# Two small-head attention stages of a four-layer decoder: projections two sequences ahead, and 128-row score products

## The chip, the cores and the metric

The kernel runs on one core of a Trainium2 chip. The metric is device time in microseconds (us), from the first instruction to the last as the host's runs give it. Three runs of the kernel before took 2227.37, 2227.56 and 2228.8 us; the median is 2227.56 us. The profiled execution took 2229.75 us, 2.2 us above that median, and its span (first to last recorded instruction) is 2227.9 us.

The engines are PE (TensorE: matmuls and transposes, with PEld its weight loads), DVE (VectorE), ACT (ScalarE), POOL (GpSimd) and SP (which issues DMAs). Each has its own instruction stream, executed in order; semaphores tie the streams together.

## The reference, cut to what matters

Four decoder layers, each of self-attention, cross-attention and a feed-forward part, act on `x` of 8 sequences, 128 tokens, 256 features: twelve stages, each `x = x + f(layernorm(x))`. The stages that the change touches are three.

```python
# stage 1 (layer 0 cross-attention) and, causal and without biases, stage 3 (layer 1 self-attention)
q = X @ Wq.T + bq;  k = enc @ Wk.T + bk;  v = enc @ Wv.T + bv      # 32 query heads in 8 groups of 4, head size 8
scores = einsum('bgrqd,bgkd->bgrqk', q, k) / sqrt(8)               # masked with -inf
out = einsum('bgrqk,bgkd->bgrqd', softmax(scores), v).reshape(...) @ Wo.T + bo
# stage 10 (layer 3 cross-attention): attention between channels, 8 heads of 16 tokens
qk = einsum('bdm,bdn->bmn', qh, kh) * scale;  ret = einsum('bmn,bcn->bcm', softmax(qk), vh)
```

Stage 2, which follows stage 1, is a feed-forward part that builds one-hot matrices from an index list; stage 4 follows stage 3.

## The kernel before

The twelve stages run one after the other on all engines: a stage begins on an engine when the DVE has counted the stage before as done. Only loads, and a few pieces of work that are written ahead of that wait (`pool_scatter`, L1201 to L1206: 16 POOL instructions that build a one-hot matrix for stage 2), run across a boundary. Nothing is reordered by a scheduler: each engine executes the code in the order in which its function writes it.

Stages 1 and 3 are written by `pe_heads`, `dve_heads`, `act_heads` and `pool_heads`; one call of each is one stage. A sequence `b` is cut into four units `u = 4b + p` of eight heads. The steps of one unit are:

- scores (L739, L743 on PE): the mask is put into two PSUM banks by bf16 products with the identity, and two f32 products of 512 columns add the scores of four heads each. Their contraction runs over a strip of 32 partitions, which holds one group's queries `QB` and its padded keys `KP`; the two products of a unit use two neighbouring strips.
- maxima (L700, DVE, 128x1024), eight exponentials with their sums (L869, ACT), eight transposes of the probabilities into PSUM (L689, PE), and the copy of these 1024 columns to SBUF (L705, DVE).
- the products with the values (`mix`, L756), for two units at once, 128x32 weights in four column groups.

Once per sequence come the projection of queries and keys (`project_qk`, L719), its copies (L797 to L803, DVE), the padded keys (L892, POOL, two instructions of 128x512), the projection of the values (`project_v`, L727) and four small copies (L812, L814), the reciprocal of the 32 sums spread over 256 columns (L820, DVE), its transposes (L695) and copy (L709, ACT), the division (L827), the output projection (L764) and the residual sum (L834). PE issues, for each unit, transposes(u), scores(u+2) and then one of these extra steps: after p = 0 `mix(b-1, 1)` and the transposed sums, after p = 1 `project_qk(b+1)`, after p = 2 `output(b-1)` and `mix(b, 0)`, after p = 3 `project_v(b+1)`.

Stage 10 (`pe_chan` and its fellows) has the same cycle with four heads of 256 columns to a unit; its strips (L905) stay as they are in the change. There DVE makes all 32 copies (L705), and four reciprocals at the end of a sequence (L953).

In stage 2 the DVE line L1216 scales an 8x64 table, PE transposes it (L1278) and multiplies it out (L1281), and DVE applies the result (L1224); the layer norm of stage 2 comes after that.

Of the kernel before, what the change touches and what calls it, by code (L numbers as in the profile page):

```python
# [23 lines left out]
P = 128  # L24
B = 8
# [105 lines left out]
def build(nc, D, out, stages):  # L131
    ctx = ExitStack()
    with ctx:
# [50 lines left out]
        mix_ready = tally("mix_ready")  # L184
        mix_done = tally("mix_done")
# [484 lines left out]
        QB = work[:, 6656:6912].rearrange("p (c t) -> p c t", c=2)  # L670
        KB = work[:, 6912:7168].rearrange("p (c t) -> p c t", c=2)
        RS, RT_, ZT = work[:, 7168:7424], work[:, 7424:7680], work[:, 7680:7936].rearrange("p (c t) -> p c t", c=2)
        nmaxp = [work[:, 7936 + 8 * r:7944 + 8 * r] for r in range(2)]
        sumsp = [work[:, 7952 + 32 * r:7984 + 32 * r] for r in range(2)]
# [5 lines left out]
        VX = [v.rearrange("p (g j n) -> p g j n", g=8, j=4) for v in (arena_a[:, 15360:16384], work[:, 2048:3072])]  # L680
# [11 lines left out]
        def pe_sums_turned(b):  # L692
            pe.wait_ge(recip_ready.sem, recip_ready.at(b + 1))
# [16 lines left out]

        def pe_heads(s, c):
            def project_qk(b):
                pe.wait_ge(xnt_done.sem, xnt_done.at(b + 1))
                pe.wait_ge(aux_done.sem, aux_done.at(b - 1))
# [8 lines left out]
            def project_v(b):  # L723
                pe.wait_ge(proj_done.sem, proj_done.at(3 * b + 2))
                src = ctxT if c.cross else xnT
# [5 lines left out]
            def scores(u):  # L731
# [15 lines left out]
            def mix(b, half):  # L747
# [5 lines left out]
                for j in range(4):  # L753
                    for q in range(4):
                        pt = PTH[(2 * half + q // 2) % 4]
                        last = pe.matmul(MX[32 * q:32 * q + 32, half * P:(half + 1) * P], VX[b % 2][:, 4 * half + q, j, :],  # L756
# [12 lines left out]
            project_v(0)  # L769
            scores(0)  # L770
            scores(1)
            for u in range(NU):
# [13 lines left out]
                if p == 3 and b + 1 < B:  # L786
                    project_v(b + 1)
# [4 lines left out]
        def dve_heads(s, c):  # L792
            def copy_qk(b):
                dve.wait_ge(proj_ready.sem, proj_ready.at(2 * b + 1))
                bank = PJQ[:, 0:512].rearrange("p (n c t) -> p n c t", n=2, c=2)
                if c.bq is None:
                    dve.tensor_scalar(QB, bank[:, 0, :, :], c.scale, None, ALU.mult).then_inc(proj_done.sem, 1)  # L797
                    dve.tensor_copy(KB, bank[:, 1, :, :]).then_inc(proj_done.sem, 1)
                else:
                    for m in range(2):  # L800
                        last = dve.tensor_scalar(QB[:, m, :], bank[:, 0, m, :], c.bq[:, m:m + 1], c.scale, ALU.add, ALU.mult)
# [4 lines left out]
            def copy_v(b):  # L806
                dve.wait_ge(proj_ready.sem, proj_ready.at(2 * b + 2))
                bank = PJQ[:, 0:64].rearrange("p (g d) -> p g d", g=8)
                for j in range(4):
                    out_ = VX[b % 2][:, :, j, 8 * j:8 * j + 8]  # L810
                    if c.bv is None:
                        last = dve.tensor_copy(out_, bank)  # L812
                    else:
                        last = dve.tensor_tensor(out_, bank, c.bv.rearrange("p (g d) -> p g d", g=8), ALU.add)  # L814
                last.then_inc(proj_done.sem, 1)

            def invert_sums(b):
                dve.wait_ge(exp_done.sem, exp_done.at(4 * b + 4))
                dve.wait_ge(aux_ready.sem, aux_ready.at(b))
                dve.reciprocal(RS.rearrange("p (h d) -> p h d", h=32), sumsp[b % 2].unsqueeze(2).to_broadcast([P, 32, 8])  # L820
                               ).then_inc(recip_ready.sem, 1)
# [19 lines left out]
            copy_v(0)  # L841
            dve_maxima(0, 8)
            dve_maxima(1, 8)
            for u in range(NU):
# [4 lines left out]
                if p == 1:  # L849
                    if b + 1 < B:  # L850
                        copy_qk(b + 1)
# [1911 lines left out]
```

## Time and profile before

| | |
|---|---|
| median of 3 runs | 2227.56 us |
| profiled execution, its span | 2229.75 us, 2227.9 us |
| PE busy | 1962.9 us, 88% of the span |
| DVE, ACT, POOL busy | 51%, 35%, 20% |
| stage 1 | about 329 to 499 us |
| stage 3 | about 650 to 816 us |
| stage 10 | about 1893 to 2012 us |

The shares of busy time are averages over twelve stages with different limits. For this change one reads the three stages by themselves: first the busy time of each engine in one sequence, then the order of PE's instructions with the waits in brackets, and then, engine by engine, what those waits wait for. In a row of the timeline the first number is the start in us, the second the time covered, and `[0.34 <-DVE ...]` the idle time before it and what ended it.

### The profile page before, as it was taken

What the parts mean: (1) busy time and instruction counts of PE and PEld (TensorE: products, weight loads), DVE (VectorE), ACT (ScalarE), POOL (GpSimd) and SP (SyncE); (2) the same over time, 40 slices, a digit from 0 to 9 for tenths busy, and PEclk for the clock granted to TensorE, in tenths of its full rate; (3) what the DMA queues carried; (4) which work ended last, traced back from release to release, by engine and by line L of the source; (5) the groups of instructions that cost most, each with busy time, mean ns of one, the idle gap of its engine ahead of it and who ended that gap; (6) DMA issues with size and microseconds to landing.
All of it is one profiled execution on the core that took longest, in us unless ns stands there. A gap on an engine that the chain in (4) does not pass through costs nothing.

```text
span 2227.9 us, 34312 instructions
## 1 busy us (share of the span) xinstructions
PE 1962.9 (88%) x11619; PEld 1539.5 (69%) x11629; DVE 1127.5 (51%) x2109; ACT 779.2 (35%) x2860; POOL 446.4 (20%) x454
## 2 busy tenths in 40 slices
PE   7999988877988876997999989999869976788997
PEld 6999975544655553655888868889759963555674
DVE  4444546765236755553555544444440115895443
ACT  2222226664126652322455532222213322563221
POOL 0111131132001101110343311111002210111772
PEclk9999988997999987998999999999969996798999
DMA  9000000000020000103000030000035536000333
GB/s 305 0 0 0 0 27 19 1 1 1 0 97 1 2 1 29 43 14 151 1 0 0 0 151 1 0 0 0 1 130 175 188 119 198 4 1 24 98 102 114
DMA packets 38327, 111.39 MB, mean 50 GB/s; under 512 B 7214, under 2 KB 20726, under 8 KB 32118
## 3 DMA queue, kind: packets, MB, share of 16 engines
q1 hardware_dynamic: 31494, 91.54, 11.9%
q0 software_dynamic: 6720, 18.36, 2.6%
q8 instruction: 69, 1.13, 0.2%
q14 instruction: 44, 0.36, 0.1%
HBM read 97.56 MB, written 12.32 MB: 49 GB/s over the span
## 4 chain that ended last, share of the span: by engine, by line
PE 51%; DVE 7%; issue 3%; ACT 1%; POOL 1%; DMA 0%; DVEq 0%; POOLq 0%; SPq 0%; ACTq 0%
PE bank L419 8%; PE bank L476 5%; PE bank L1403 5%; PE bank L1556 4%; PE bank L1567 4%; PE bank L428 3%; PE bank L465 3%; PE bank L441 3%; PE bank L1903 3%; PE bank L1382 2%; PE bank L1920 2%; PE bank L1835 1%; PE bank L380 1%; PE bank L689 1%; DVE arena_b L705 1%
## 5 line engine op out<-in xcount | busy, mean ns | idle before, releaser
L419 PE MATMUL bank<-work,arena_a 128*128 128x256 f32 x1024 | 233.6, 381 | 2.1 <-ACT xnT L313 2.1
L373 POOL TENSOR_TENSOR work<-work,small 128x512 f32<-128x512 f32 x98 | 102.0, 1041 | 663.0 <-DVE small L367 663.0
L419 PEld LDWEIGHTS bank<-work,arena_a 128*128 128x128 f32 x1024 | 195.6, 191 | 29.7 <-ACT xnT L313 2.9
L869 ACT ACTIVATE work<-bank,work 128x128 f32<-128x128 f32 x512 | 180.1, 380 | 100.5 <-DVE work L700 100.4
L604 ACT ACTIVATE work<-bank 128x512 f32<-128x512 f32 x96 | 57.3, 597 | 397.6 <-PE bank L465 397.6
L361 ACT ACTIVATE work<-bank,small 128x128 f32<-128x128 f32 x392 | 138.7, 366 | 164.7 <-DVE small L354 164.7
L700 DVE TENSOR_REDUCE work<-bank 128x8 f32<-128x1024 f32 (+1 forms) x96 | 116.9, 1218 | 39.3 <-PE bank L743 36.7
L689 PE MATMUL bank<-ident,work 128*128 128x128 f32 x768 | 108.4, 287 | 26.5 <-ACT work L984 13.7
L476 PE MATMUL bank<-arena_a,work 128*128 128x256 f32 x512 | 127.3, 393 | 1.4 <-ACT work L604 1.4
L689 PEld LDWEIGHTS bank<-ident,work 128*128 128x128 f32 x768 | 88.3, 147 | 51.3 <-ACT work L984 21.6
L465 PE MATMUL bank<-work 128*128 128x128 f32 x768 | 106.7, 283 | 17.0 <-issue 14.0
L428 PE MATMUL bank<-arena_a,work 128*128 128x256 f32 x512 | 121.1, 379 | 0.0
L465 PEld LDWEIGHTS bank<-work 128*128 128x128 f32 x768 | 100.5, 196 | 26.4 <-issue 23.2
L1403 PE MATMUL bank<-xnT,arena_a 128*128 128x512 f32 x256 | 117.6, 603 | 0.6 <-ACT xnT L313 0.6
L869 ACT ACTIVATION_READ_ACCUMULATOR work<-bank,work 128x1 f32 x512 | 111.9, 219 | 0.0
L351 DVE TENSOR_REDUCE small<-bank 128x4 f32<-128x512 f32 x98 | 67.6, 690 | 86.2 <-PE bank L441 79.0
L326 PE MATMUL bank<-ident,work 128*128 128x128 f32 x144 | 33.7, 423 | 87.3 <-DVE work L301 87.1
L476 PEld LDWEIGHTS bank<-arena_a,work 128*128 128x128 f32 x512 | 94.4, 194 | 14.0 <-ACT work L604 2.0
L441 PE MATMUL bank<-work 128*128 128x128 f32 x768 | 102.1, 276 | 0.0
L441 PEld LDWEIGHTS bank<-work 128*128 128x128 f32 x768 | 99.6, 194 | 2.8
L428 PEld LDWEIGHTS bank<-arena_a,work 128*128 128x128 f32 x512 | 92.4, 190 | 10.0
L705 DVE COPY arena_a<-bank 128x1024 f32<-128x1024 f32 x64 | 77.3, 1207 | 37.4 <-PE bank L689 35.6
(356 smaller groups left out, 3869.6 us busy)
## 6 DMA issues: line engine op xcount, KB each, us to landing
arena_a<-in_fc SPq DMA_DIRECT2D x23, 1028.0 KB, 5.0
arena_b<-in_fc SPq DMA_DIRECT2D x8, 1024.0 KB, 13.3
arena_a<-pairs SPq DMA_DIRECT2D x24, 256.0 KB, 5.3
arena_a<-in_w13e SPq DMA_DIRECT2D x4, 1408.0 KB
arena_a<-in_codes SPq DMA_DIRECT2D x8, 384.0 KB, 3.2
arena_a<-in_scales SPq DMA_DIRECT2D x8, 384.0 KB, 3.7
arena_b<-in_w2e SPq DMA_DIRECT2D x2, 1408.0 KB
arena_a<-in_wq SPq DMA_DIRECT2D x4, 512.0 KB, 10.6
```

The costliest lines, as they stand in the source:

```text
L361: last = act.activation(PR[:, r, cols], SC[r][:, cols], ACT.Exp, bias=smax[:, r, j:j + 1], scale=scale, accum_out=(sums[:, r, j:j + 1] if ...
L373: pool.tensor_tensor(probs, probs, rsum[:, r, 0:nh].unsqueeze(2).to_broadcast([P, nh, w]), ALU.mult).then_inc(probs_ready.sem, 1)
L419: last = pe.matmul(PJ[n][:, j * nt:(j + 1) * nt], w[:, k, h * P:(h + 1) * P], v[:, k, :], start=(k == 0), stop=(k == DC - 1))
L428: last = pe.matmul(PJ[2][:, t * nv:(t + 1) * nv], src[:, k, t * P:(t + 1) * P], c.wv[:, k, g * nv:(g + 1) * nv], start=(k == 0), stop=(k = ...
L441: last = pe.matmul(SC[g % 2][:, j * P:(j + 1) * P], q[:, j, :], kk[:, 0 if c.gqa else j, :], start=not c.causal, stop=True, skip_group_che ...
L465: mm = pe.matmul(ZP[:, j * P:(j + 1) * P], vals, PT[:, j, :], start=True, stop=True)
L476: mm = pe.matmul(OP[:, t * DM:(t + 1) * DM], ZS[:, part:part + P], c.wo[:, c.nh * g + j, :], start=(j == 0), stop=(j == c.nh - 1))
L689: last = pe.transpose(TPP[:, j * P:(j + 1) * P], ring(u, j), ident[:, :])
L700: dve.tensor_reduce(nmaxp[u % 2][:, 0:n], SCP[u % 2].rearrange("p (j t) -> p j t", j=n), AX, ALU.max, negate=True).then_inc(max_ready.sem, 1)
L705: dve.tensor_copy(ring[u % 4], TPP).then_inc(probsT_done.sem, 1)
L869: last = act.activation(PRP[u % 2][:, j * P:(j + 1) * P], SCP[u % 2][:, j * P:(j + 1) * P], ACT.Exp, bias=nmaxp[u % 2][:, j:j + 1], scale=1.0,
L1403: last = pe.matmul(bank[:, :], c.up[r](g, f, k), xnT[:, k, h * 512:(h + 1) * 512], start=(k == 0), stop=(k == DC - 1))
```

## The change

In stages 1 and 3:

- The scores contract over all 128 partitions. POOL makes, beside the padded keys, four copies of the queries in which all but one strip is zero (`QMH`, with the 0/1 table `strips4`, one more small load), and the score product takes one such copy as weights and the padded keys of all strips as the moving operand. Queries, padded and masked operands are double-buffered (`QB`, `KPH`, `QMH`).
- Queries and keys are projected two sequences ahead: `project_qk(1)` before the first scores, then `project_qk(b+2)` after p = 3, and `project_v(b+1)` after p = 1.
- The four value copies become one, into a padded layout (`VX`), so that the two memsets at a stage's start cover 1280 instead of 1024 columns.
- The DVE inverts only the 32 sums, and POOL spreads them over 256 columns (`spread`), for each sequence after the next one's padded operands.
- The bias sum on POOL (L888) comes one sequence later.

In stage 10 the reciprocals are handled in the same way (16 sums, four POOL copies), and the last of four transposed copies of a sequence is made by ACT, after the exponentials of the unit that follows, instead of by DVE.

```diff
             def scores(u):
                 for i in range(2):
-                    rows = slice(32 * (2 * (u % 2) + i), 32 * (2 * (u % 2) + i) + 32)
-                    last = pe.matmul(SCP[u % 2][:, 512 * i:512 * (i + 1)], QB[rows, half, :], KP[rows, half, :],
+                    last = pe.matmul(SCP[u % 2][:, 512 * i:512 * (i + 1)], QMH[b % 2][:, half, 2 * (u % 2) + i, :],
+                                     KPH[b % 2][:, half, :],
                                      start=False, stop=True)
...
             project_v(0)
+            project_qk(1)
             scores(0)
...
                     mix(b - 1, 1)
+                    pe.wait_ge(proj_done.sem, proj_done.at(min(3 * b + 5, 3 * B)))
                     pe_sums_turned(b - 1)
                 if p == 1 and b + 1 < B:
-                    project_qk(b + 1)
+                    project_v(b + 1)
...
-                if p == 3 and b + 1 < B:
-                    project_v(b + 1)
+                if p == 3 and b + 2 < B:
+                    project_qk(b + 2)
...
+        def dve_invert_sums(b, n):
+            dve.wait_ge(exp_done.sem, exp_done.at(4 * b + 4))
+            dve.wait_ge(spread_sums.sem, spread_sums.at(b))
+            dve.reciprocal(inverse[:, 0:n], sumsp[b % 2][:, 0:n]).then_inc(recip_ready.sem, 1)
...
         def pool_heads(s, c):
+            def spread(b):
+                pool.wait_ge(recip_ready.sem, recip_ready.at(b + 1))
+                pool.wait_ge(aux_ready.sem, aux_ready.at(b))
+                pool.tensor_copy(RS.rearrange("p (h d) -> p h d", h=32), inverse.unsqueeze(2).to_broadcast([P, 32, 8])
+                                 ).then_inc(spread_sums.sem, 1)
...
                 for half in range(2):
                     pool.wait_ge(proj_done.sem, proj_done.at(3 * b + 2))
-                    pool.tensor_tensor(KP[:, half, :].rearrange("p (j t) -> p j t", j=4),
+                    pool.tensor_tensor(QMH[b % 2][:, half, :, :], QB[b % 2][:, half, :].unsqueeze(1).to_broadcast([P, 4, P]),
+                                       strips4[:, :].unsqueeze(2).to_broadcast([P, 4, P]), ALU.mult
+                                       ).then_inc(pool_own, G.up())
+                    pool.wait_ge(pool_own, G.now())
+                    pool.tensor_tensor(KPH[b % 2][:, half, :].rearrange("p (j t) -> p j t", j=4),
...
+                if b >= 1:
+                    spread(b - 1)
+            spread(B - 1)
...
         def dve_chan(s):
-                dve_copy_transposed(u, PTC)
+                if p < 3:
+                    dve_copy_transposed(u, PTC)
...
         def act_chan(s):
             for u in range(NU):
                 exps(u)
+                if u % 4 == 0 and u:
+                    copy_transposed(u - 1)
```

How the instructions stand before and after, at three places. First PE in stage 1 in the middle of a sequence, before: transposes (L689), mask (L739), scores (L743), then `mix`, the transposed sums, and `project_qk` after the next unit.

```order
L689 MATMUL bank<-ident,work 128x128 x8
L739 MATMUL bank<-mask,ident 128x512 x2
L743 MATMUL bank<-work 128x512 x2
L756 MATMUL bank<-arena_a 32x128 x16
L695 MATMUL bank<-ident,work 128x128 x2
L689 MATMUL bank<-ident,work 128x128 x8
L739 MATMUL bank<-mask,ident 128x512 x2
L743 MATMUL bank<-work 128x512 x2
L719 MATMUL bank<-xnT,arena_b 128x128 x4
L719 MATMUL bank<-ctxT,arena_b 128x128 x4
```

The same place after the change, with its line numbers: L694 are the transposes, L749 the mask, L752 the scores, L737 `project_v`.

```order
L694 MATMUL bank<-ident,work 128x128 x8
L749 MATMUL bank<-mask,ident 128x512 x2
L752 MATMUL bank<-work,arena_a 128x512 x2
L767 MATMUL bank<-arena_a,work 32x128 x16
L700 MATMUL bank<-ident,work 128x128 x2
L694 MATMUL bank<-ident,work 128x128 x8
L749 MATMUL bank<-mask,ident 128x512 x2
L752 MATMUL bank<-work,arena_a 128x512 x2
L737 MATMUL bank<-arena_b,ctxT 128x64 x2
```

The number of score products is the same, their weights come from `arena_a` (`QMH`), and the place of `project_qk` after p = 1 is taken by `project_v`.

Second, POOL at the end of stage 1 after the change: masked queries (L907), padded keys (L911), spread sums (L893), and then the 16 instructions of `pool_scatter` (L1238, before: L1205).

```order
L907 TENSOR_TENSOR arena_a<-work,strips 128x512
L911 TENSOR_TENSOR work<-work,heads 128x512
L907 TENSOR_TENSOR arena_a<-work,strips 128x512
L911 TENSOR_TENSOR work<-work,heads 128x512
L893 COPY work<-small 128x256 x2
L1238 TENSOR_SCALAR arena_b<-arena_b,small 128x256 x16
```

Before, the last padded keys (L892) stood directly ahead of L1205; now the two last spreads, which need the sums of sequences 6 and 7, stand between.

Third, ACT in stage 10 after the change: exponentials (L1001, four to a unit), the new copy (L994) and the copy of the turned sums (L714, before: L709).

```order
L994 ACTIVATE arena_b<-bank 128x1024
L1001 ACTIVATE work,small<-bank,small 128x256 x4
L714 ACTIVATE work<-bank 128x256
L1001 ACTIVATE work,small<-bank,small 128x256 x12
L994 ACTIVATE arena_b<-bank 128x1024
```

The copy of the fourth unit's probabilities stands behind the exponentials of the next sequence's first unit.

## Rows read from the trace of the kernel before

**Rows 1.** Stretches of stage 1: length, busy PE, PEld, DVE, ACT, POOL; clock; DMA.
```profile
343.00:365.00 22.00, 19.43 (x115) 9.96 (x114) 11.62 (x12) 13.33 (x75) 6.73 (x4) 0.78 0.00 1
419.00:437.00 18.00, 15.70 (x142) 9.73 (x138) 13.66 (x19) 11.59 (x64) 2.04 (x2) 1.00 0.01 2
```

**Rows 2.** Timeline of PE in one sequence of stage 1.
```profile
422.15 1.05 PE L689 MATMUL bank<-ident,work 128*128 128x128 f32 x8
423.03 0.59 PE L739 MATMUL bank<-mask,ident 128*128 128x512 bf16 x2
...
424.61 1.08 PE L756 MATMUL bank<-arena_a,work 128*32 128x128 f32 x32
...
426.40 1.06 PE L689 MATMUL bank<-ident,work 128*128 128x128 f32 x8 [0.34 <-DVE arena_a L705]
...
430.77 1.04 PE L689 MATMUL bank<-ident,work 128*128 128x128 f32 x8
433.09 0.60 PE L739 MATMUL bank<-mask,ident 128*128 128x512 bf16 x2 [1.28 <-POOL work L892]
```

**Rows 3.** Timeline of PE, two narrow windows inside one unit of stage 1.
```profile
423.24 0.38 PE L739 MATMUL bank<-mask,ident 128*128 128x512 bf16 x1
423.55 0.70 PE L743 MATMUL bank<-work 32*128 32x512 f32 x2
...
424.09 0.59 PE L743 MATMUL bank<-work 32*128 32x512 f32 x2
```

**Rows 4.** Timeline of PE in stage 5: f32 products of 128 rows, 512 columns.
```profile
999.23 2.31 PE L1403 MATMUL bank<-xnT,arena_a 128*128 128x512 f32 x5
1001.37 0.59 PE L1382 MATMUL bank<-arena_a,work 128*128 128x256 f32 x2
```

**Rows 5.** PE's waits, 652 to 800 us (total us, times, longest).
```profile
PE bank L739 <- POOL work L892: 8.1, 8, 1.1
...
PE bank L689 <- DVE arena_a L705: 2.0, 6, 0.3
```

**Rows 6.** Timeline of DVE and POOL at the start of stage 1.
```profile
328.39 1.21 DVE L2565 TENSOR_TENSOR mask<-row_mask,pair_mask 128x1024 bf16<-128x1024 uint8 x1
...
329.64 1.83 DVE L2569 TENSOR_SCALAR mask<-mask 128x1024 bf16<-128x1024 bf16 x1
...
330.23 0.95 POOL L882 MEMSET work<- 128x1024 f32 x1
```

**Rows 7.** Timeline, the end of stage 1 and the start of stage 2.
```profile
470.74 14.44 POOL L1205 TENSOR_SCALAR arena_b<-arena_b,small 128x256 f32<-128x256 f32 x16
...
492.84 1.74 DVE L820 RECIPROCAL work<-work 128x256 f32<-128x256 f32 x1
...
494.64 0.44 PE L695 MATMUL bank<-ident,work 128*128 128x128 f32 x2 [0.58 <-DVE work L820]
...
501.19 0.24 DVE L1216 TENSOR_SCALAR arena_b<-arena_b,small 8x64 f32<-8x64 f32 x1
...
512.04 4.05 POOL L1267 TENSOR_TENSOR arena_b<-arena_b,arena_a 96x2048 f32<-96x2048 f32 x1 [26.87 <-ACT arena_a L1243]
```

**Rows 8.** Timeline of DVE and POOL in stage 2.
```profile
526.48 4.35 POOL L1267 TENSOR_TENSOR arena_b<-arena_b,arena_a 96x2048 f32<-96x2048 f32 x1 [10.38 <-ACT arena_a L1248]
...
527.07 8.33 DVE L1110 TENSOR_TENSOR work<-work,tri 128x512 f32<-128x512 f32 x1
...
530.79 4.06 POOL L1269 TENSOR_TENSOR arena_a<-arena_a 128x2048 f32<-128x2048 f32 x1
```

**Rows 9.** Timeline of PE and DVE in one sequence of stage 10.
```profile
1971.51 1.09 PE L689 MATMUL bank<-ident,work 128*128 128x128 f32 x8 [0.74 <-ACT work L984]
...
1980.76 1.21 DVE L700 TENSOR_REDUCE work<-bank 128x4 f32<-128x1024 f32 x1
...
1984.00 1.09 PE L689 MATMUL bank<-ident,work 128*128 128x128 f32 x8 [0.74 <-ACT work L984]
```

**Rows 10.** A group of the page: copies on ACT.
```profile
L604 ACT ACTIVATE work<-bank 128x512 f32<-128x512 f32 x96 | 57.3, 597 | 397.6 <-PE bank L465 397.6
```

More of the change, by code:

```diff
@@ L669, in build @@
         PRP = [work[:, 1024 * r:1024 * (r + 1)] for r in range(2)]
-        QB = work[:, 6656:6912].rearrange("p (c t) -> p c t", c=2)
+        QB = [work[:, 5376 + 256 * r:5632 + 256 * r].rearrange("p (c t) -> p c t", c=2) for r in range(2)]
+        KPH = [work[:, 3328 + 1024 * r:4352 + 1024 * r].rearrange("p (r n) -> p r n", r=2) for r in range(2)]
         KB = work[:, 6912:7168].rearrange("p (c t) -> p c t", c=2)
         RS, RT_, ZT = work[:, 7168:7424], work[:, 7424:7680], work[:, 7680:7936].rearrange("p (c t) -> p c t", c=2)
-        nmaxp = [work[:, 7936 + 8 * r:7944 + 8 * r] for r in range(2)]
-        sumsp = [work[:, 7952 + 32 * r:7984 + 32 * r] for r in range(2)]
+        nmaxp = [small[:, 96 + 8 * r:104 + 8 * r] for r in range(2)]
+        sumsp = [small[:, 112 + 32 * r:144 + 32 * r] for r in range(2)]
+        inverse = small[:, 176:208]
+        QMH = [arena_a[:, 8448 + 1024 * r:9472 + 1024 * r].rearrange("p (r s t) -> p r s t", r=2, s=4) for r in range(2)]
+        strips4 = sb("strips4", [P, 4])
         heads4 = sb("heads4", [P, 4])
@@ L679, in build @@
         PTH = [arena_a[:, 11264 + 1024 * r:12288 + 1024 * r] for r in range(4)]
-        VX = [v.rearrange("p (g j n) -> p g j n", g=8, j=4) for v in (arena_a[:, 15360:16384], work[:, 2048:3072])]
+        VX = [work[:, 2048:3328], work[:, 7936:9216]]
         PTC = [arena_b[:, 9728 + 1024 * r:10752 + 1024 * r] for r in range(4)]
@@ L800, in copy_qk @@
                     for m in range(2):
-                        last = dve.tensor_scalar(QB[:, m, :], bank[:, 0, m, :], c.bq[:, m:m + 1], c.scale, ALU.add, ALU.mult)
+                        last = dve.tensor_scalar(QB[b % 2][:, m, :], bank[:, 0, m, :], c.bq[:, m:m + 1], c.scale, ALU.add, ALU.mult)
                     last.then_inc(proj_done.sem, 1)
@@ L807, in copy_v @@
                 dve.wait_ge(proj_ready.sem, proj_ready.at(2 * b + 2))
[L808 to L821, printed above, removed]
+                out_ = VX[b % 2].rearrange("p (g j n) -> p g j n", g=8, j=4)[:, :, :, 0:8]
+                shape = [P, 8, 4, 8]
+                bank = PJQ[:, 0:64].rearrange("p (g d) -> p g d", g=8).unsqueeze(2).to_broadcast(shape)
+                if c.bv is None:
+                    dve.tensor_copy(out_, bank).then_inc(proj_done.sem, 1)
+                else:
+                    dve.tensor_tensor(out_, bank, c.bv.rearrange("p (g d) -> p g d", g=8).unsqueeze(2).to_broadcast(shape),
+                                      ALU.add).then_inc(proj_done.sem, 1)
             def divide(b):
@@ L885, in pool_heads @@
             for b in range(B):
-                if b == 1 and c.bo is not None:
+                if b == 2 and c.bo is not None:
                     pool.wait_ge(xn_ready.sem, xn_ready.at(B))
@@ L945, in dve_chan @@
         def dve_chan(s):
-            def invert_sums(b):
-                dve.wait_ge(exp_done.sem, exp_done.at(4 * b + 4))
-                dve.wait_ge(aux_ready.sem, aux_ready.at(b))
-                rs = RS.rearrange("p (m q e d) -> p m q e d", m=2, q=4, e=2)
-                sums = sumsp[b % 2][:, 0:16].rearrange("p (e q m) -> p e q m", e=2, q=4)
-                for m in range(2):
-                    for e in range(2):
-                        last = dve.reciprocal(rs[:, m, :, e, :], sums[:, e, :, m].unsqueeze(2).to_broadcast([P, 4, 16]))
-                last.then_inc(recip_ready.sem, 1)
             def add_out(b):
@@ L997, in pool_chan, with spread @@
         def pool_chan(s):
+            def spread(b):
+                pool.wait_ge(recip_ready.sem, recip_ready.at(b + 1))
+                pool.wait_ge(aux_ready.sem, aux_ready.at(b))
+                rs = RS.rearrange("p (m q e d) -> p m q e d", m=2, q=4, e=2)
+                sums = inverse[:, 0:16].rearrange("p (e q m) -> p e q m", e=2, q=4)
+                for m in range(2):
+                    for e in range(2):
+                        last = pool.tensor_copy(rs[:, m, :, e, :], sums[:, e, :, m].unsqueeze(2).to_broadcast([P, 4, 16]))
+                last.then_inc(spread_sums.sem, 1)
             for r in range(2):
@@ L1014, in pool_chan @@
                 last.then_inc(slice_ready.sem, 1)
+                if b >= 1:
+                    spread(b - 1)
+            spread(B - 1)
         valid = small[:, 64:72]
```

37 lines of the change are left out of this document (23 added, 14 removed).

## The prediction

> **What bounds the kernel now.** I read the stretches first, then PE's timeline, then what its waits wait for. In 18 us of stage 1 at the full granted clock (1.00, the level of 2.4 GHz) PE is busy 15.70 us, DVE 13.66, ACT 11.59 and POOL 2.04 [rows 1]: PE sets the pace, and what is added to it is paid unless a wait of PE goes in exchange. Two waits in a sequence go: transposes wait 0.34 us for a copy that stood behind the long reciprocal, and once per sequence the mask starts 2.32 us after the transposes (433.09 less 430.77), where 0.88 us is the distance without a wait (423.03 less 422.15): 1.44 us lost to POOL's padded keys [rows 2].
>
> Stage 10 is another case. Its sequence lasts 12.49 us from one first unit's transposes to the next (1984.00 less 1971.51), and these transposes wait 0.74 us for ACT's exponentials, which wait for the maxima that end at 1981.97 [rows 9].
>
> **The score products.** In a unit of stage 1, two of the four half-products of f32 start at 423.55 and two at 424.09: the two strips run beside one another. From the start of the last mask (423.24) to the next instruction on PE (424.61) pass 1.37 us [rows 2, 3]. A half-product over 128 rows with 512 columns takes 0.43 us, four of five starts between 999.23 and 1001.37 [rows 4]. With all 128 rows in use there is nothing beside which it could run: 0.22 us for the mask and 4 x 0.43 make 1.93 us. That is 0.56 us more per unit, 32 units make 18.1 us in stage 1 and 18.1 in stage 3. Bounds: nothing, if the strips in truth run one after the other, and 18.1 per stage; I take 18.1, since the narrow windows show two pairs.
>
> **What the early projection takes away.** Padded operands are then ready some three units before their scores. Seven sequences of stage 1 lose the wait of 1.44 us, 10.1 us. In stage 3 the profile's list has 8.1 us in 8 waits [rows 5]; one is the stage's start, which stays, and with the 0.16 us by which the bracket (1.28) falls short of 1.44 the seven others come to 8.7 us. The waits for the copy are 2.0 us in stage 3 [rows 5], and as much in stage 1. At the end of each stage PE waits 0.58 us for the long reciprocal [rows 7]; a reciprocal of 32 numbers and a POOL copy end before `mix` does, so this goes too. That `project_qk(1)` comes ahead of the first scores adds no work, since it is missing from the last sequence; POOL's second instruction at the start is hidden behind it. The four value copies that become one, and the shorter reciprocal, are DVE time beside a busy PE: nothing. The small table is one more load during stage 0: nothing.
>
> Stage 1: 18.1 - 10.1 - 2.0 - 0.6 = +5.4. Stage 3: 18.1 - 8.7 - 2.0 - 0.6 = +6.8. The waits could shrink to less than nothing only if PE ran ahead of ACT; the exponentials have nothing added to them, so I keep 1 us per stage for it on either side.
>
> **The start of stage 1.** DVE scales a mask (L2569) for 1.83 us, ending at 331.47, just after POOL's two memsets (to 331.18); the next DVE instruction starts the layer norm [rows 6]. Memsets of 1280 columns, each a quarter longer than 0.95 us, move that by +0.5.
>
> **The boundary from stage 1 to stage 2.** `pool_scatter`, 14.44 us of instructions back to back, ran from 470.74, in the shadow of stage 1. Now the last spread stands ahead of it. The last reciprocal starts at 492.84; I give it 0.3 us (an eighth of its 1.74 and a start), semaphore and spread 0.6 (between nothing and the 0.90 of one of the 16 pieces), and `pool_scatter` runs from 493.7 to 508.2. L1216, a DVE instruction from SBUF to SBUF, would be due at 501.19, less 0.6 [rows 7]. Whether it can run beside POOL is the question. For: L1110 started at 527.07 and took 8.33 us, through two POOL instructions without a gap, and ended 0.55 us after the second (534.85) [rows 8]; L2569 likewise ended 0.29 us after two memsets [rows 6]. Against: L2565 ran its 1.21 us from 328.39 while POOL was occupied [rows 6]. None of these is a table scaled while POOL scales. Bounds: nothing, and 508.2 - 500.6 = 7.6 us; I take 7.6, as two of three rows do, and the one kindred in its operation (L2569, a tensor_scalar) is among them. PE, DVE and the layer norm of stage 2 follow L1216 in a chain, so all of it is paid. It is counted from 500.6, the end of the stage as already shortened by 0.6, and so stands in the sum beside that -0.6.
>
> The Trainium skill (SBUF — State Buffer, section Who interferes with whom) says that VectorE and GpSimd share one pair of SBUF ports by an exclusive lock, that a tensor_scalar between SBUF operands and a VectorE instruction with two SBUF inputs contend for it, and that whoever comes second fully blocks. Of L1110 and L2569 the trace agrees (8.33 and 1.83 us); L2565 has two SBUF inputs and was not held up. By that rule L1216 waits and the sum is as above; without it, it is 7.6 less.
>
> **Stage 10.** DVE loses 1.13 us of copying and most of the reciprocals per sequence. But the copy now stands on ACT behind the next unit's exponentials, and the transposes of that unit need both: copying 512 columns takes ACT 0.60 us [rows 10], so 1024 cost between 0.60 and 1.19, and I take 1.0. The maxima on which those exponentials wait end where they did: between the second unit's transposes and them DVE does a copy, maxima, the residual sum and another copy, back to back, and none of these goes. So the sequence becomes 12.49 + 1.0. The first boundary falls into the slow start; six remain: +6.0. Bounds: 6 x -0.74 = -4.4, if a lighter DVE took the wait away, and 6 x 1.19 = +7.1.
>
> **Sum.** 5.4 + 6.8 + 0.5 + 7.6 + 6.0 = +26.3. On the profiled execution's 2229.75 us that is 2256.1, on the median of the runs, 2.2 us lower, 2253.9 us. Terms of which each could be smaller (waits of ACT that shorten with longer scores at a stage's start, perhaps 0.6 each) make me say 2253.
>
> **Rivals.**
> *No port wait.* L1216 runs beside POOL, as L2565 did; POOL's next work is due at 512.04 [rows 7], after 508.2, so the move costs nothing. 2253 - 7.6 = 2245.
> *The clock rises.* The granted clock was 0.78 in the first 22 us of units in stage 1 [rows 1], so 4.8 us went to the lower level (1.2 GHz). A PE without waits may keep the higher one; with as much in stage 3 the time is some 8 us lower, 2245. Against it: 419 to 437 has 1.00 with the waits in it.
> *Stage 10 was DVE's.* If the lighter DVE brings the exponentials forward so far that the wait of 0.74 goes, -4.4 takes the place of +6: 2253 - 10.4 = 2243. Against it stands the bracket: PE waits for ACT, not for DVE.
> *Strips in series.* If the pairs at 423.55 and 424.09 are only issued together, full products cost nothing more, and the gain of the removed waits stands alone: 2253 - 36.2 = 2217, faster than before. It decides from a unit's scores taking 1.37 us from the last mask on, not 1.93. Against it: two series of 0.43 do not fit into 0.54 (424.09 less 423.55).
>
> **How the numbers follow.** The forecast has 0.50, with a range of its own of 2246 to 2259; no port wait 0.18, the clock 0.08, stage 10 as DVE's 0.09, strips in series 0.10, and 0.05 for something dearer. A difference of 0.2% (4.5 us) is about what a measurement of this kernel can tell from none. The three middle rivals have 0.35 together; where two or three of them come at once the time is near that of before (2253 - 7.6 - 8 - 10.4 = 2227), which takes 0.12 of it: 0.09 within 0.2%, 0.03 below. Faster: 0.10 + 0.03 = 0.13. Within: 0.09. Slower: 0.50 + 0.05 + 0.23 = 0.78. The range reaches to the lower edge of no change, 2223, and leaves out 0.13 below and 0.05 above: 2223 to 2260.
>
> **What would show it.** In the profile of the changed kernel: the score products of a unit start 0.43 us apart, four in a row, and no pairs; the mask of stage 1 waits nowhere for POOL, and the sequence takes 18.7 to 18.9 us against 18.4; POOL's `pool_scatter` starts after the last reciprocal of stage 1, and L1216's successor shows several us of duration ending with it; in stage 10 the first unit's transposes wait for an ACT copy and their distance is 13.4 us. I am wrong if score pairs still overlap, if the table is scaled at once, or if the sequence of stage 10 is shorter than 12.5 us.

## The result, and the profile after

The changed kernel takes 2246.67 us (median of 6 runs, 2241.04 to 2251.71) against 2228.18 us of the kernel before (6 runs): a ratio of 1.0078, 95% interval 1.0064 to 1.0093. It is slower, as forecast, by 18.5 us where 25.4 were forecast. The profiled execution has a span of 2246.7 us.

The stages, cut at the first layer-norm instruction of DVE (L281 before, L282 after; stage 0 from its own, at 10 us), in the profiled executions, us:

| stage | before | after | difference | forecast |
|---|---|---|---|---|
| 0 | 321.40 | 322.75 | +1.35 | +0.5 |
| 1, with the boundary to 2 | 178.48 | 179.81 | +1.3 | +5.4 and +7.6 |
| 2 | 143.57 | 146.25 | +2.7 | 0 |
| 3 | 163.19 | 168.21 | +5.0 | +6.8 |
| 4 and 5 | 218.81 | 213.63 | -5.2 | 0 |
| 10 | 116.95 | 130.70 | +13.75 | +6.0 |
| the others | 1075.56 | 1075.45 | -0.1 | 0 |

So the sign is right and the time lies inside the range, and two terms of the sum are not right: the boundary is too dear, stage 10 too cheap.

Each column is one profile, and a stage's length differs between profiles of the same code. The five experiments that leave stages 1 and 3 as changed (e3, e4, e5, e9 and e10, of which three add under 1 us at the boundary) have, with the changed kernel, 176.8 to 179.8 us in stage 1 and 166.7 to 170.2 in stage 3; over all eleven profiles after the change, whose code is the same there, stage 0 has 319.3 to 323.5 and stage 2 143.6 to 147.1. So of these differences only those of stages 3, 5 and 10 are clear of that spread; stage 1 with its boundary came out as long as before.

PE in stage 1 after the change, one sequence (timeline: start, time covered, engine, line, operation, count, and in brackets the idle time before it and what ended it). L694 are the transposes, L749 the mask, L752 the scores, L767 `mix`:

```profile
422.46 1.08 PE L767 MATMUL bank<-arena_a,work 128*32 128x128 f32 x32 [0.87 <-DVE x L842]
423.48 1.09 PE L694 MATMUL bank<-ident,work 128*128 128x128 f32 x8
424.40 0.59 PE L749 MATMUL bank<-mask,ident 128*128 128x512 bf16 x2
424.84 1.88 PE L752 MATMUL bank<-work,arena_a 128*128 128x512 f32 x4
426.55 1.05 PE L728 MATMUL bank<-xnT,arena_b 128*128 128x128 f32 x8
...
442.16 1.09 PE L694 MATMUL bank<-ident,work 128*128 128x128 f32 x8
```

and two narrow windows of it, in each of which a further half-product begins:

```profile
424.84 0.59 PE L752 MATMUL bank<-work,arena_a 128*128 128x512 f32 x1
...
425.27 1.02 PE L752 MATMUL bank<-work,arena_a 128*128 128x512 f32 x2
```

The half-products start 0.43 us apart, where [rows 3] had two pairs 0.54 us apart: from 424.84 to the next instruction (426.55) pass 1.71 us, 4 x 0.43. A sequence lasts 18.68 us (442.16 less 423.48); before it was 18.37, from a `mix` at 418.13 to the next at 436.49, the row of which is

```profile
418.13 1.08 PE L756 MATMUL bank<-arena_a,work 128*32 128x128 f32 x32 [0.69 <-DVE x L834]
```

The waits of PE in stage 1 after (total us, times, longest):

```profile
PE bank L767 <- DVE x L842: 5.8, 7, 0.9
PE bank L694 <- ACT work L878: 3.1, 3, 2.1
```

The waits of the mask for POOL's padded keys and of the transposes for the copy [rows 2, 5] are not among them in the whole list. One wait grew: `mix` for DVE's residual sum, from 0.69 to 0.87 us.

The stretches of [rows 1], moved by 2 and 5 us with the work in them (length, busy PE, PEld, DVE, ACT, POOL, granted clock, DMA):

```profile
345.00:367.00 22.00, 19.05 (x95) 11.92 (x98) 10.24 (x12) 11.52 (x64) 5.99 (x6) 0.87 0.00 1
424.00:442.00 18.00, 17.13 (x144) 11.74 (x142) 12.25 (x16) 11.21 (x62) 4.51 (x5) 1.00 0.01 2
```

PE has gone from 15.70 to 17.13 us in 18. And the clock of stage 1 is higher: 0.87 for 0.78 at its start, and before two stretches of its middle stood below full speed, which after are at 1.00. First before, then after:

```profile
390.00:400.00 10.00, 8.12 (x54) 5.07 (x58) 6.48 (x10) 7.11 (x41) 2.04 (x2) 0.85 0.00 0
480.00:490.00 10.00, 7.64 (x77) 5.10 (x69) 7.33 (x9) 7.17 (x39) 5.17 (x6) 0.83 0.00 0
```

```profile
390.00:400.00 10.00, 10.00 (x87) 7.17 (x86) 6.83 (x10) 6.24 (x34) 4.51 (x5) 1.00 0.00 1
480.00:490.00 10.00, 10.00 (x74) 5.96 (x72) 6.24 (x6) 6.68 (x38) 0.40 (x1) 1.00 0.01 2
```

The boundary to stage 2, and the start of stage 1, as [rows 7] and [rows 6] (timeline of DVE and POOL):

```profile
497.72 14.40 POOL L1238 TENSOR_SCALAR arena_b<-arena_b,small 128x256 f32<-128x256 f32 x16
...
503.70 0.38 DVE L1249 TENSOR_SCALAR arena_b<-arena_b,small 8x64 f32<-8x64 f32 x1
```

```profile
329.94 2.83 DVE L2602 TENSOR_SCALAR mask<-mask 128x1024 bf16<-128x1024 bf16 x1
330.22 2.27 POOL L897 MEMSET work<- 128x1280 f32 x2
```

`pool_scatter` runs across the table's scaling (L1249, before L1216), which needs 0.38 us instead of 0.24: it isn't held until 512.1. At the start of stage 1 the mask (L2602) is held to 0.28 us after the second memset, 1.0 us longer than before. In the timeline it begins ahead of the first memset: POOL was then still in another instruction, a table of 128x2048 compared (L1231, a tensor_scalar), to 330.27.

Stage 10 as [rows 9]: the first unit's transposes of three sequences, and ACT's copy. Before, the first unit waited 0.74 us, and the third unit of the same sequence had a wait of its own, some 6.5 us later:

```profile
1978.02 1.09 PE L689 MATMUL bank<-ident,work 128*128 128x128 f32 x8 [0.88 <-ACT work L984]
```

After:

```profile
1952.54 1.06 PE L694 MATMUL bank<-ident,work 128*128 128x128 f32 x8 [1.88 <-ACT arena_b L994]
...
1965.84 1.94 PE L694 MATMUL bank<-ident,work 128*128 128x128 f32 x8 [1.89 <-ACT arena_b L994]
1967.71 2.08 PE L927 MATMUL bank<-ctxn,work 32*128 32x256 f32 x8
...
1982.12 1.62 PE L694 MATMUL bank<-ident,work 128*128 128x128 f32 x8 [1.88 <-ACT arena_b L994]
1983.67 2.08 PE L927 MATMUL bank<-ctxn,work 32*128 32x256 f32 x8
```

```profile
1951.36 1.03 ACT L994 ACTIVATE arena_b<-bank 128x1024 f32<-128x1024 f32 x1
```

```profile
1952.50:1965.80 13.30, 10.71 (x98) 7.21 (x98) 9.54 (x11) 8.81 (x35) 2.66 (x12) 0.99 0.01 2
1965.80:1982.10 16.30, 13.70 (x98) 8.92 (x99) 9.63 (x11) 8.83 (x35) 2.67 (x12) 0.80 0.00 0
```

A sequence at full clock lasts 13.30 us (1965.84 less 1952.54). The next, with the same instructions, lasts 16.28: behind a wait of 1.89 us the transposes take 1.94 instead of 1.06 us, and the granted clock over it is 0.80, that is, PE stood at the lower level (1.2 GHz) for part of it.

### The profile page after: what moved, and what is told of

It is laid out like the page before. It is cut to its first block, busy times and chain, and to the rows that moved or that the text cites. A ratio compares the mean times of both kernels' runs of the same rounds, so it can differ in the third digit from the quotient of the medians.

```text
span 2246.7 us, 34399 instructions
## 1 busy us (share of the span) xinstructions
PE 1996.4 (89%) x11629; PEld 1578.7 (70%) x11629; DVE 1084.5 (48%) x2029; ACT 784.4 (35%) x2868; POOL 491.7 (22%) x534
## 3 DMA queue, kind: packets, MB, share of 16 engines
HBM read 97.56 MB, written 12.32 MB: 49 GB/s over the span
## 4 chain that ended last, share of the span: by engine, by line
PE 81%; DVE 9%; issue 5%; ACT 2%; POOL 1%; DMA 1%; DVEq 0%; SPq 0%; POOLq 0%; ACTq 0%
PE bank L420 12%; PE bank L477 8%; PE bank L429 5%; PE bank L1436 5%; PE bank L752 5%; PE bank L466 4%; PE bank L1589 4%; PE bank L442 4%; PE bank L694 4%; PE bank L1600 4%; PE bank L1936 2%; PE bank L1340 2%; PE bank L1415 2%; PE bank L381 2%; PE bank L1953 2%
## 5 line engine op out<-in xcount | busy, mean ns | idle before, releaser
L878 ACT ACTIVATE work<-bank,small 128x128 f32<-128x128 f32 x512 | 180.0, 381 | 90.6 <-DVE small L705 90.3
L362 ACT ACTIVATE work<-bank,small 128x128 f32<-128x128 f32 x392 | 138.8, 366 | 163.9 <-DVE small L355 163.9
L705 DVE TENSOR_REDUCE small<-bank 128x8 f32<-128x1024 f32 (+1 forms) x96 | 117.3, 1223 | 70.5 <-PE bank L752 54.7
L694 PE MATMUL bank<-ident,work 128*128 128x128 f32 x768 | 109.7, 289 | 26.4 <-ACT arena_b L994 11.3
L694 PEld LDWEIGHTS bank<-ident,work 128*128 128x128 f32 x768 | 90.7, 149 | 47.2 <-issue 21.3
L752 PE MATMUL bank<-work,arena_a 128*128 128x512 f32 x256 | 122.4, 601 | 0.0
L878 ACT ACTIVATION_READ_ACCUMULATOR work<-bank,small 128x1 f32 x512 | 112.6, 220 | 0.0
L477 PEld LDWEIGHTS bank<-arena_a,work 128*128 128x128 f32 x512 | 94.4, 194 | 14.0 <-ACT work L605 2.0
```

The source lines that it names most:

```text
L362: last = act.activation(PR[:, r, cols], SC[r][:, cols], ACT.Exp, bias=smax[:, r, j:j + 1], scale=scale, accum_out=(sums[:, r, j:j + 1] if ...
L477: mm = pe.matmul(OP[:, t * DM:(t + 1) * DM], ZS[:, part:part + P], c.wo[:, c.nh * g + j, :], start=(j == 0), stop=(j == c.nh - 1))
L694: last = pe.transpose(TPP[:, j * P:(j + 1) * P], ring(u, j), ident[:, :])
L705: dve.tensor_reduce(nmaxp[u % 2][:, 0:n], SCP[u % 2].rearrange("p (j t) -> p j t", j=n), AX, ALU.max, negate=True).then_inc(max_ready.sem, 1)
L752: last = pe.matmul(SCP[u % 2][:, 512 * i:512 * (i + 1)], QMH[b % 2][:, half, 2 * (u % 2) + i, :], KPH[b % 2][:, half, :], start=False, sto ...
L878: last = act.activation(PRP[u % 2][:, j * P:(j + 1) * P], SCP[u % 2][:, j * P:(j + 1) * P], ACT.Exp, bias=nmaxp[u % 2][:, j:j + 1], scale=1.0,
```

## The experiments

All are edits of the changed kernel; ratios are against the kernel before, run on the same chip. Lengths of the stages in the profiled executions, us:

| kernel | stage 1 | stage 3 | stage 10 | median us | ratio (95%) |
|---|---|---|---|---|---|
| before | 178.48 | 163.19 | 116.95 | 2228.2 | 1 |
| changed | 179.81 | 168.21 | 130.70 | 2246.7 | 1.0078 (1.0064 to 1.0093) |
| e1 strips | 166.26 | 155.69 | 130.56 | 2225.2 | 0.9983 (0.9970 to 0.9997) |
| e2 late projection | 201.42 | 186.85 | 130.10 | 2289.6 | 1.0284 (1.0256 to 1.0313) |
| e3 copy on DVE | 177.54 | 168.23 | 114.10 | 2230.1 | 0.9996 (0.9981 to 1.0012) |
| e4 filled wait | 177.67 | 168.32 | 120.68 | 2233.5 | 1.0030 (1.0014 to 1.0045) |
| e6 mix later | 172.77 | 163.20 | 136.23 | 2240.5 | 1.0034 (1.0007 to 1.0061) |
| e7 strips, copy on DVE | 166.51 | 155.61 | 114.21 | 2210.8 | 0.9915 (0.9898 to 0.9931) |
| e8 strips, copy, mix later | 161.33 | 150.32 | 114.18 | 2194.3 | 0.9847 (0.9826 to 0.9868) |

**Strips again, early projection kept (e1).**

```diff
-   last = pe.matmul(SCP[...], QMH[b % 2][:, half, 2 * (u % 2) + i, :], KPH[b % 2][:, half, :], ...)
+   rows = slice(32 * (2 * (u % 2) + i), 32 * (2 * (u % 2) + i) + 32)
+   last = pe.matmul(SCP[...], QB[b % 2][rows, half, :], KPH[b % 2][rows, half, :], ...)
-   pool.tensor_tensor(QMH[b % 2][:, half, :, :], QB..., strips4..., ALU.mult)
```

> Changed kernel with the score products back on strips of 32 rows (unmasked queries, the masked copies left out on POOL); early projection, single value copy, spread sums and stage 10 stay. Pairs theory: a unit is 0.57 us shorter, a sequence of stages 1 and 3 lasts 16.4 us instead of 18.69, each stage 18 us less, total near 2246 - 36 = 2210. Rival, series: the pairs were only issued together, nothing gained, 2246. Rival, another engine: PE then waits for DVE or ACT, a sequence lasts some 17.5 us, total near 2228.

```profile
427.90 0.66 PE L737 MATMUL bank<-arena_b,ctxT 128*128 128x64 f32 x4
428.88 1.09 PE L694 MATMUL bank<-ident,work 128*128 128x128 f32 x8 [0.32 <-ACT work L879]
429.81 0.59 PE L749 MATMUL bank<-mask,ident 128*128 128x512 bf16 x2
430.33 1.13 PE L753 MATMUL bank<-work 32*128 32x512 f32 x4
431.39 1.13 PE L776 MATMUL bank<-arena_b,work 128*128 128x256 f32 x4
...
445.79 0.44 PE L694 MATMUL bank<-ident,work 128*128 128x128 f32 x2 [0.32 <-ACT work L879]
```

The timeline of PE has four half-products in 1.06 us again (430.33 to 431.39) instead of 1.71. A sequence lasts 16.91 us (from these transposes to 445.79), 1.77 less than changed, not 2.27: PE now waits 0.32 us for the exponentials, and the value projection behind a strip product (L737) covers 0.66 us instead of 0.55. Stages 1 and 3 are 13.6 and 12.5 us shorter. The pairs are real; of the 18.1 us that the wide products cost by the spacing of the half-products, a stage gets back some 13, since a PE that is ahead waits elsewhere.

**Projections one sequence ahead again, 128-row scores kept (e2).** The edit is cut to PE's side; DVE's copies change places with it.

```diff
-   project_qk(1)
...
-   if p == 1 and b + 1 < B: project_v(b + 1)
+   if p == 1 and b + 1 < B: project_qk(b + 1)
-   if p == 3 and b + 2 < B: project_qk(b + 2)
+   if p == 3 and b + 1 < B: project_v(b + 1)
```

> Changed kernel with the projections one sequence ahead, in the order of the kernel before; 128-row scores with masked queries stay. Theory that early projection hides POOL: the wait of the mask comes back with 1.4 us and grows by 1.0 us, since POOL makes a masked query ahead of the first padded key; a sequence lasts 18.7 + 2.4 = 21.1 us, total near 2246 + 2 x 7 x 2.4 = 2280. Rival, that the wait only changes its name (the 0.87 us for the residual sum goes when PE is late for another reason): about 1.5 us per sequence, 2267. Rival, that POOL was never the limit: 2246.

```profile
431.33 0.60 PE L750 MATMUL bank<-mask,ident 128*128 128x512 bf16 x2 [2.40 <-POOL work L910]
...
452.52 0.61 PE L750 MATMUL bank<-mask,ident 128*128 128x512 bf16 x2 [2.40 <-POOL work L910]
```

A sequence lasts 21.19 us, and the mask waits 2.40 us, 1.1 more than in [rows 2]: POOL's masked query stands ahead of the padded key. Stages 1 and 3 are 21.6 and 18.6 us longer than changed. The total, 2289.6 us, is 10 us above the 2280 expected. With the kernel before and the first experiment this is a square: strips with late projection 178.5 us in stage 1, with early 166.3; 128 rows with late 201.4, with early 179.8. Early projection is worth 12 us with strips and 22 with 128 rows; 128 rows cost 14 to 23 us. (The kernel before also has the four value copies and the long reciprocal, and each corner is one profile, of which those of the same code differ by up to 3 us.)

**Stage 10: the fourth copy back on DVE (e3).**

```diff
-   if p < 3:
-       dve_copy_transposed(u, PTC)
+   dve_copy_transposed(u, PTC)
...
-   if u % 4 == 0 and u:
-       copy_transposed(u - 1)
...
-   copy_transposed(NU - 1)
```

> Changed kernel, in stage 10 alone the fourth transposed copy of a sequence back on DVE; the short reciprocal and POOL's four copies stay. Theory that the copy behind the exponentials costs the stage its 13.75 us: the wait of 1.88 us goes, stage 10 lasts 117 us or a little less, the granted clock stays at 1.00 in it, total near 2246 - 14 = 2232 (2228 if the shorter reciprocals now pay on DVE). Rival, that the reciprocals on POOL cost it: 2246.

```profile
1948.49 1.09 PE L694 MATMUL bank<-ident,work 128*128 128x128 f32 x8 [0.88 <-ACT work L1000]
...
1960.81 1.09 PE L694 MATMUL bank<-ident,work 128*128 128x128 f32 x8 [0.88 <-ACT work L1000]
```

The wait ahead of the first unit's transposes is 0.88 us instead of 1.88, a sequence takes 12.32 us (12.49 before), and the stage 114.1: 16.6 us less than changed, 2.9 less than before. The copy on ACT is the cause; the short reciprocal with POOL's copies, all that is then left of the change in this stage, is a small gain.

**Stage 10: PE kept busy in its wait (e4).** Twelve transposes that nobody reads, ahead of the first unit's.

```diff
+   if p == 0 and b:
+       for j in range(12):
+           pe.transpose(PJQ[:, 256:384], ident[:, :], ident[:, :])
    pe_transposed(u, block)
```

> Changed kernel, in stage 10 alone PE makes 12 transposes that nobody reads (about 1.5 us) in the wait ahead of the first unit's transposes of a sequence. Theory that PE's wait of 1.88 us brings the clock down in four of six sequences: with PE occupied the clock stays at 1.00, each sequence lasts 13.3 us, none 16.3, total near 2246 - 9 = 2237. Rival, that the clock falls whatever PE does there: 2246. Rival, that the added work is late: 0.2 us per sequence more, 2248.

```profile
1969.77 1.53 PE L956 MATMUL bank<-ident 128*128 128x128 f32 x12
1971.73 1.06 PE L694 MATMUL bank<-ident,work 128*128 128x128 f32 x8 [0.42 <-ACT arena_b L997]
...
1985.02 1.06 PE L694 MATMUL bank<-ident,work 128*128 128x128 f32 x8 [0.43 <-ACT arena_b L997]
```

```profile
1971.70:1985.00 13.30, 12.17 (x110) 8.52 (x111) 9.53 (x11) 8.82 (x35) 2.67 (x12) 1.00 0.01 1
1985.00:1998.30 13.30, 12.17 (x110) 8.51 (x111) 9.53 (x11) 8.82 (x35) 2.66 (x12) 1.00 0.01 2
```

PE does more and the stage is 10 us shorter: every sequence lasts 13.29 us, as the undisturbed one of the changed kernel, at a granted clock of 1.00. Seven profiles with stage 10 as changed have 130.05 to 136.2 us for it, the one with the wait filled 120.7. So of the 13.75 us some 4 are the longer wait itself and some 10 the clock that this wait brings down.

**A wide scaling in the middle of `pool_scatter` (e5).** One more DVE instruction ahead of the table's.

```diff
+   dve.tensor_scalar(work[:, 0:512], work[:, 0:512], 1.0, None, ALU.mult).then_inc(dve_own, V.up())
    dve.tensor_scalar(eaw, eaw, em[:, 2:3], None, ALU.mult).then_inc(slice_ready.sem, 1)
```

> Changed kernel with one more DVE instruction ahead of the scaled table of stage 2: it scales 128x512 f32 in SBUF, in place, by 1.0, in the middle of pool_scatter's 16 POOL instructions. Lock theory of the prediction: it waits for the last of them, some 8 us, and stage 2 starts 8 us later. Rival, that such POOL instructions let DVE in at the end of the one in progress: under 1.6 us for both DVE instructions, stage 2 1 us later at most. Rival, no hindrance at all: about 0.6 us, as long as 512 columns need.

```profile
496.57 0.64 DVE L1249 TENSOR_SCALAR work<-work 128x512 f32<-128x512 f32 x1
496.90 1.09 POOL L1238 TENSOR_SCALAR arena_b<-arena_b,small 128x256 f32<-128x256 f32 x1
497.13 0.45 DVE L1250 TENSOR_SCALAR arena_b<-arena_b,small 8x64 f32<-8x64 f32 x1
```

Timeline of DVE and POOL: two DVE instructions in 1.01 us, in the midst of 16 POOL instructions. The POOL piece that begins while they run took 1.09 us, where the others take 0.92 to 0.94. The added instruction (to 497.21) ends 0.28 us after the piece in progress had ended (496.93), as the mask's did after the second memset. So the second rival holds, though 0.64 us by itself is near the 0.6 us of the third: DVE gets in between two POOL instructions, and POOL gives way. The prediction's lock to the end of `pool_scatter` is refuted. The time, one run of 2250.7 us, can't tell 0.8 us from nothing.

**The same with other DVE instructions**, a mask of 128x1024 bf16 scaled (e9), and two f32 tables added (e10).

```diff
+   dve.tensor_scalar(mask16[:, :, :], mask16[:, :, :], 1.0, None, ALU.mult).then_inc(dve_own, V.up())
```

> As the fifth experiment, but the added DVE instruction scales the mask, 128x1024 bf16, by 1.0 (the form of L2602, which the two memsets at the start of stage 1 held until 0.28 us after their end in every profile). Theory that the form of the DVE instruction decides: it is held to the end of pool_scatter, some 8 us. Rival, that the POOL instruction decides (memset holds, tensor_scalar lets DVE in): under 2 us.

```profile
498.19 0.62 DVE L1249 TENSOR_SCALAR mask<-mask 128x1024 bf16<-128x1024 bf16 x1
```

```diff
+   dve.tensor_tensor(work[:, 0:512], work[:, 0:512], work[:, 512:1024], ALU.add).then_inc(dve_own, V.up())
```

> As the fifth experiment, but the added DVE instruction adds two tables of 128x512 f32 in SBUF (the form of L1110, held through two POOL instructions for 8.33 us). Theory that two inputs in SBUF make the difference: held to the end of pool_scatter, some 8 us. Rival, that the POOL instruction decides (tensor_tensor holds, tensor_scalar lets DVE in): under 2 us.

```profile
500.87 0.69 DVE L1249 TENSOR_TENSOR work<-work 128x512 f32<-128x512 f32 x1
```

Neither was held to the end of `pool_scatter`. The scaled mask ends 0.28 us after the piece in progress, as in e5. The addition shows no delay at all: 0.69 us is what an addition of this size takes in the kernel before with POOL idle:

```profile
525.62 0.69 DVE L1106 TENSOR_TENSOR work<-work 128x512 f32<-128x512 f32 x1
```

The one run of each took 2240.3 and 2250.1 us and says nothing of so small a difference. The form of the DVE instruction alone isn't what decides: the same forms were held through two memsets (2.83 us) and through two POOL tensor_tensors (8.33 us [rows 8]). Nor is it the kind of the POOL instruction in progress alone. In ten of the eleven profiles after the change the mask's scaling (L2602; other line numbers in the experiments) began while POOL's tensor_scalar of 128x2048 was in progress, and it was not let in at the end of that one but only after the two memsets that follow it without a gap. And the mask's instruction ahead of it (L2565 before), which [rows 6] show unhindered, was held in five profiles, in all of which it began 1.28 us into that POOL instruction; where it began 3.7 us into it or later, it took its 1.21 us. From e3, timeline of DVE and POOL (L1227 is the changed kernel's L1231, L2594 its L2598, L2598 its L2602):

```profile
321.59 5.44 POOL L1227 TENSOR_SCALAR arena_b<-arena_b,iotap 128x2048 bf16<-128x2048 f32 x1
322.87 3.50 DVE L2594 TENSOR_TENSOR mask<-row_mask,pair_mask 128x1024 bf16<-128x1024 uint8 x1
326.41 3.12 DVE L2598 TENSOR_SCALAR mask<-mask 128x1024 bf16<-128x1024 bf16 x1
326.98 2.27 POOL L897 MEMSET work<- 128x1280 f32 x2
```

So the moment at which DVE comes counts too, and e10's addition, which came in the second half of its piece, doesn't show that two inputs are never held beside a tensor_scalar. What decides when DVE gets in stays open.

**Mix later (e6).** The first half of the value products after the fourth unit's scores instead of the third's.

```diff
-   if p == 2:
-       if b: output(b - 1)
-       mix(b, 0)
-   if p == 3 and b + 2 < B: project_qk(b + 2)
+   if p == 2 and b: output(b - 1)
+   if p == 3:
+       mix(b, 0)
+       if b + 2 < B: project_qk(b + 2)
```

> Changed kernel with the first half of the value products (mix) of a sequence issued after the fourth unit's scores instead of the third's, so that DVE's residual sum runs beside PE's work. Theory that the wait of 0.87 us for the residual sum is paid on PE: a sequence of stages 1 and 3 lasts 17.8 us instead of 18.69, total near 2246 - 14 x 0.87 = 2234. Rival, that PE then waits for ACT's exponentials instead: 2246.

```profile
433.06 1.09 PE L694 MATMUL bank<-ident,work 128*128 128x128 f32 x8
...
450.97 1.09 PE L694 MATMUL bank<-ident,work 128*128 128x128 f32 x8
```

A sequence lasts 17.91 us, 0.77 less than 18.68. The waits of PE in stage 1 no longer have the residual sum (L842); those for ACT stand at 4.7 us for 3.1. Stage 1 is 7.0 us shorter and stage 3 5.0, together 12.0, where 14 x 0.87 = 12.2 were expected; by the sequences it is 14 x 0.77 = 10.8, and the rest lies inside the spread of stage 1. The total moved by less, since stage 10 took 136.2 us in this profile, the clock again. Judged by its median alone this run would have been misread.

**The two repairs together (e7), and all three (e8).**

> Strips of 32 rows (as in the first experiment) and the fourth copy of stage 10 on DVE (as in the third), early projections kept. Theory that the two parts add: stages 1 and 3 as with strips (166 and 156 us), stage 10 114 us, ratio to the kernel before 0.9983 - 0.0074 = 0.991, near 2208. Rival, that a stage's gain is given back by the clock elsewhere: 0.995.

The parts add: 166.5, 155.6 and 114.2 us, 2210.8 us in all, ratio 0.9915 against 0.991 expected.

> The last two together: strips, fourth copy on DVE, and mix later. Theory that the wait of 0.68 us for the residual sum goes from 14 sequences: 9.5 us below the kernel without it, a sequence 16.2 us, total near 2198. Rival, that the exponentials, for which PE waits 0.32 us with strips, take it over: the wait moves there, a sequence 16.7 us or more, 2205.

```profile
411.32 1.09 PE L694 MATMUL bank<-ident,work 128*128 128x128 f32 x8 [0.32 <-ACT work L879]
...
427.33 1.09 PE L694 MATMUL bank<-ident,work 128*128 128x128 f32 x8 [0.32 <-ACT work L879]
```

A sequence lasts 16.01 us, with one wait of 0.32 us left in it. The total, 2194.3 us, is 1.5% below the kernel before and 2.3% below the changed one (0.9847 by 1.0078): this version beats both. It keeps the early projections, the single value copy and the spread sums, and leaves out the 128-row products and ACT's copy. Of the 16.5 us between it and e7, 10.5 lie in stages 1 and 3; another 5.2 are in stage 8, which is the same in both.

## Why the prediction was right, and where not

**The score products: right.** A unit's mask and scores cost 0.56 us more, from the half-products' spacing, and e1 gave it back. The rival of strips in series is refuted.

**What the early projection takes away: right in kind, with one wait more.** The mask's wait, the copy's and the one at the stage's end are gone. The prediction's 18.7 to 18.9 us for a sequence came out at 18.68. It didn't look for what is late next: the residual sum's wait grew by 0.18 us, and with 0.87 us it was the largest left in a sequence. So that this came out is in part luck: that wait was missing from the sum, and other instructions came out shorter than it had them (0.5 us instead of 0.34 went ahead of the transposes, and three instructions that follow a score product cost some 0.1 us less each).

**Stages 1 and 3: the size.** +5.4 and +6.8 came out as +1.3 (with the boundary) and +5.0. Per sequence the sum had 0.56 x 4 - 1.44 - 0.34 = +0.46; +0.31 was measured. In stage 1 the rival of the clock had a share: the stretches at 0.85 and 0.83 before are at 1.00 after. By those rows some 3 us of full-speed work came back (15% and 17% missing of 10 us each), and another 2 us in the first 22, which went from 0.78 to 0.87. (The prediction's 4.8 us is what the lower level cost in those 22 us, not the time spent at it.) The experiments bear on it: in all ten profiles with early projections the clock stays at 1.00 from 30 us into the stage to near its end, and with late ones and a wait of 2.40 us (e2) four stretches of 10 us there are at 0.83. No run was made that puts a price on it by itself, and a single profile of stage 1 is uncertain by 3 us.

**The boundary: the step that failed.** The prediction took +7.6 us, "as two of three rows do"; measured are 0.14 us. The two rows spoke of memsets and of POOL's tensor_tensor, and were counted as kin by their DVE instruction. e5, e9 and e10 show that in the row of POOL's tensor_scalars DVE is let in after the piece in progress, if not before. The Trainium skill (SBUF — State Buffer, section Who interferes with whom) says that whoever comes second blocks while the other has the ports for its whole instruction. That agrees with the 0.38 us of L1249, which in all eight profiles without an added instruction ends 0.04 us after the POOL piece in progress; the prediction had stretched the block over a row of sixteen instructions. It does not agree with the masks and with L1110, which were held through two POOL instructions. The row that the prediction set against the lock, L2565, proved no more: e3 and four other profiles hold the same instruction for 2.3 us.

**The start of stage 1:** +0.5 forecast, 1.0 measured. The rule used (0.29 us after the second memset) held to 0.01 us in all twelve profiles, and the wider memsets cost 0.43 of the 0.5: 2.27 us for two instead of 1.84 (329.34 to 331.18). The rest is that they began 0.9 us later than before (330.22 for 329.34), where DVE itself came 0.3 us later: POOL's instructions ahead of them ended later. That part changes from profile to profile (the mask took 2.25 to 3.12 us in the eleven), so it is no price of the change.

**Stage 10: mis-sized by half.** The copy behind the exponentials was found, its length was right (1.03 us for 1.0), and the sequence came out at 13.30 us for 13.4 (12.49 + 1.0 is 13.49). What was missed is that a single wait of 1.88 us, where before two of 0.74 and 0.88 stood apart, can take the clock down: e4 puts 10 us on it. The prediction treated the clock as a gain alone, as a rival for stage 1.

**What fell out of the sum.** Stages 4 and 5 are 5.2 us shorter and stage 2 is 2.7 longer, with the granted clock in their first stretches; nothing in them was changed. Stage 2 belongs to no term: e3 and e4, with the same code, have 143.6 us in it, as before. Stage 4 (39.0 us before, 36.7 to 39.2 after) lies inside its spread too. Stage 5 has 176.7 to 176.8 us in all eleven profiles since, 179.8 in the one of before, where its first 20 us stand at 0.50 and 0.88 and since then at some 0.7 and 1.00. So that part looks tied to the change, but what ties it wasn't tried.

The misses have both signs (-7.5 at the boundary, -6 in stages 1 and 3, +8 in stage 10), and so the total came closer than its terms. That it fell inside the narrow range of 2246 to 2259 is luck of this kind.

## What to carry to other kernels

A product that uses a strip of the array is cheap when a neighbour runs in another strip: look at starts in narrow windows before widening it, and price the wide form by full products nearby. When a wait goes or grows, add up its price at the higher clock, and keep a rival in which the clock falls behind the longer gap; a gap that brings the clock down costs more than itself (here 10 us beside 4), and filling it with useless work can show this. The length of one sequence and a profile's stages, not the total, say whether an edit worked, when another stage's clock moves the total by as much; and before a stage's difference of 2 or 3 us is explained, look how far profiles of the same code differ in it.

## What was not expected of the hardware

- Work that nobody reads made the kernel faster: 12 transposes (1.53 us) in each wait of stage 10 took 10 us off the stage.
- The clock doesn't fall after each such wait: behind the changed kernel's wait of 1.88 us at 1952.54 it was 0.99 over the whole sequence, and behind that at 1965.84 it was 0.50 over the next 6 us.
- DVE beside POOL: held to 0.28 us after two memsets in all twelve profiles, in ten of them from before the first memset on; for 8.33 us through two tensor_tensors; and let in within 0.4 us by tensor_scalars that follow one another without a gap, the next of which then takes 1.08 to 1.16 us instead of 0.92.
- The same DVE instruction with two inputs took 3.50 us in the five profiles in which POOL's tensor_scalar of 5.44 us had begun 1.28 us before it, and 1.21 in the seven in which it had begun 3.7 us before it or more.
